# A state-space and mixture-of-experts block: a 96-row stack for the spread of B, and both norms' scales from one power

## What was changed

The stack of B and dt grows from 64 to 96 rows. The 16 rows of C, which came out of the same projection behind the stack, become its rows 64 to 79, and B's weights fill rows 80 to 95. The tables that select a row of B and project dt have zeros in the new rows, so the extra rows add nothing. Of the scales, both are now taken from the variance v of x: the first is (v + eps)^-1/2 and the second, of the two norms together, is (v(1 + eps) + eps^2)^-1/2; they are one power of eight columns, and the second norm is made from x with a bias instead of from the first norm's result. The slots of nearly all pieces are moved.

```diff
--- before.py
+++ after.py
@@ -50,7 +50,7 @@
     EPS = 1e-5
     BC = 2 * N
     PART = N + 2 * R
-    STACK = 2 * PART
+    STACK = 3 * PART
     PAIRS = E * F // P
     assert PAIRS == N and PART == BC and R + N < PART and T * P == L and L == 512
 
@@ -59,15 +59,15 @@
 
 
 
-    AT = {"yT": 5, "m": 11, "glu": 33, "fin": 36, "xT": 7, "logits": 17, "conv0": 13, "conv1": 16, "xdbl": 20,
-          "dt": 25, "z0": 38, "z1": 40, "gT": 29}
-
-    AT_ACT = {"yT": 5, "m": 11, "glu": 33, "xT": 7, "logits": 17, "conv0": 15, "conv1": 16, "xdbl": 21,
-          "dt": 25, "z0": 38, "z1": 40, "gT": 30, "xn": 4, "moe": 4, "exp": 28, "round": 29, "ln": 36,
-          "residual": 41}
-    AT_DVE = {"yz": 4, "glu": 35, "fin": 38, "stats": 3, "xT": 10, "gates": 22, "xc0": 16, "xc1": 21, "bc": 24,
-          "z0": 40, "z1": 41, "dt": 41}
-    AT_POOL = {"norm": 1, "chosen": 20, "rest": 31, "sum": 36}
+    AT = {"yT": 5, "m": 13, "glu": 35, "fin": 39, "xT": 10, "logits": 20, "conv0": 16, "conv1": 19, "xdbl": 22,
+          "dt": 28, "z0": 41, "z1": 43, "gT": 32}
+
+    AT_ACT = {"yT": 5, "m": 13, "glu": 36, "xT": 12, "logits": 20, "conv0": 17, "conv1": 19, "xdbl": 23,
+          "dt": 28, "z0": 41, "z1": 45, "gT": 33, "xn": 4, "moe": 5, "exp": 31, "round": 31, "ln": 39,
+          "residual": 47}
+    AT_DVE = {"yz": 4, "glu": 38, "fin": 41, "stats": 3, "xT": 13, "gates": 24, "xc0": 21, "xc1": 23, "bc": 26,
+          "z0": 42, "z1": 44, "dt": 47}
+    AT_POOL = {"norm": 1, "chosen": 28, "rest": 34, "sum": 43}
     JOBS = {"yT": ["yT0", "yT1"], "m": ["m"], "glu": ["g1", "g0"], "fin": ["fin0", "fin1"], "xT": ["xnT", "xn2T"],
             "dt": ["dt0", "dt1"]}
     MISC = {i: [job for piece in AT if AT[piece] == i for job in JOBS.get(piece, [piece])] for i in range(3 * N)}
@@ -132,7 +132,7 @@
         ow_t = sb("ow_t", [P, H, D])
         gw_t = sb("gw_t", [P, 2, D])
         dtw_t = sb("dtw_t", [STACK, H, P], f32r)
-        xp_t = sb("xp_t", [P, H, STACK + N])
+        xp_t = sb("xp_t", [P, H, STACK])
         diag_d = sb("diag_d", [P, H, P])
         a_neg = sb("a_neg", [P, H, N])
         cb_half = sb("cb_half", [P, H])
@@ -145,11 +145,11 @@
         mv = sb("mv", [P, T, 2])
         rstd = sb("rstd", [P, 2, T])
         one_rstd = sb("one_rstd", [P, T])
-        vtmp = sb("vtmp", [P, T])
-        shift = sb("shift", [P, T])
-        minus_half = sb("minus_half", [P, T])
+        vtmp = sb("vtmp", [P, 2, T])
+        shift = sb("shift", [P, 2, T])
+        minus_half = sb("minus_half", [P, 2, T])
         minus_one = sb("minus_one", [P, T])
-        eps = sb("eps", [P, T])
+        minus_mean = sb("minus_mean", [P, T])
         xn = sb("xn", [P, T, D])
         xn2 = sb("xn2", [P, T, D])
         xres = sb("xres", [P, 2, T, D])
@@ -167,7 +167,7 @@
         gT = sb("gT", [E, L])
         bc2 = sb("bc2", [STACK, 2, L], f32r)
         rows = sb("rows", [P, L])
-        crow = rows[STACK:STACK + N]
+        crow = rows[2 * PART:2 * PART + N]
         dexp = sb("dexp", [P, H, L])
         drest = sb("rest_then_yz", [P, H, L])
         dt = sb("dt", [P, 2, H, L])
@@ -211,7 +211,7 @@
 
         rounded_ready = sem("rounded_ready")
         shift_ready = sem("shift_ready")
-        mv_ready, rstd_ready, xn_ready, xres_ready = sem("mv_ready"), sem("rstd_ready"), sem("xn_ready"), sem("xres_ready")
+        mv_ready, one_ready, xn_ready, xres_ready = sem("mv_ready"), sem("one_ready"), sem("xn_ready"), sem("xres_ready")
         gtop_ready, conv_ready, hi_ready, crow_ready = sem("gtop_ready"), sem("conv_ready"), sem("hi_ready"), sem("crow_ready")
         xn2T_full = sem("xn2T_full")
         xnT_hi = sem("xnT_hi")
@@ -346,7 +346,6 @@
             nc.gpsimd.memset(ones[:], 1.0)
             nc.gpsimd.memset(minus_half[:], -0.5)
             nc.gpsimd.memset(minus_one[:], -1.0)
-            nc.gpsimd.memset(eps[:], EPS)
             nc.gpsimd.drain()
 
             nc.gpsimd.affine_select(out=ident[:], in_=ones[:], compare_op=ALU.is_equal, fill=0.0, base=0,
@@ -357,20 +356,15 @@
                 pool.wait_ge(mv_ready, s.b + 1)
                 if s is not first_seq:
                     pool.wait_ge(xres_ready, s.b)
-                nc.gpsimd.tensor_tensor(vtmp[:], mv[:, :, 1], eps[:], ALU.add)
-                nc.gpsimd.tensor_tensor(shift[:], mv[:, :, 0], minus_one[:], ALU.mult)
+                nc.gpsimd.tensor_tensor(minus_mean[:], mv[:, :, 0], minus_one[:], ALU.mult)
+                nc.gpsimd.tensor_scalar(vtmp[:, 0], mv[:, :, 1], EPS, None, ALU.add)
+                nc.gpsimd.tensor_scalar(vtmp[:, 1], mv[:, :, 1], 1.0 + EPS, EPS * EPS, ALU.mult, ALU.add)
                 nc.gpsimd.drain()
-                nc.gpsimd.tensor_tensor(rstd[:, 0], vtmp[:], minus_half[:], ALU.pow)
+                nc.gpsimd.tensor_tensor(rstd[:], vtmp[:], minus_half[:], ALU.pow)
                 nc.gpsimd.drain()
-                nc.gpsimd.tensor_tensor(shift[:], shift[:], rstd[:, 0], ALU.mult).then_inc(shift_ready, 1)
-                nc.gpsimd.tensor_tensor(vtmp[:], mv[:, :, 1], rstd[:, 0], ALU.mult)
-                nc.gpsimd.tensor_tensor(one_rstd[:], rstd[:, 0], ones[:, 0:T], ALU.add)
-                nc.gpsimd.drain()
-                nc.gpsimd.tensor_tensor(vtmp[:], vtmp[:], rstd[:, 0], ALU.mult)
-                nc.gpsimd.drain()
-                nc.gpsimd.tensor_scalar(vtmp[:], vtmp[:], EPS, None, ALU.add)
-                nc.gpsimd.drain()
-                nc.gpsimd.tensor_tensor(rstd[:, 1], vtmp[:], minus_half[:], ALU.pow).then_inc(rstd_ready, 1)
+                nc.gpsimd.tensor_tensor(shift[:], minus_mean[:].unsqueeze(1).broadcast_to([P, 2, T]), rstd[:],
+                                        ALU.mult).then_inc(shift_ready, 1)
+                nc.gpsimd.tensor_scalar(one_rstd[:], rstd[:, 0], 1.0, None, ALU.add).then_inc(one_ready, 1)
 
             def softplus_rest(s):
 
@@ -457,19 +451,19 @@
 
                 act.wait_ge(shift_ready, s.b + 1)
                 for j in range(T):
-                    nc.scalar.activation(xn[:, j], xt[:, s.par, j], ACT.Identity, bias=shift[:, j:j + 1],
+                    nc.scalar.activation(xn[:, j], xt[:, s.par, j], ACT.Identity, bias=shift[:, 0, j:j + 1],
                                          scale=rstd[:, 0, j:j + 1])
-                nc.scalar.drain()
-                act.wait_ge(rstd_ready, s.b + 1)
                 for j in range(T):
-                    last = nc.scalar.activation(xn2[:, j], xn[:, j], ACT.Copy, scale=rstd[:, 1, j:j + 1])
+                    last = nc.scalar.activation(xn2[:, j], xt[:, s.par, j], ACT.Identity, bias=shift[:, 1, j:j + 1],
+                                                scale=rstd[:, 1, j:j + 1])
                 last.then_inc(xn_ready, 1)
 
             def residual(s):
 
+                act.wait_ge(one_ready, s.b + 1)
                 for j in range(T):
                     last = nc.scalar.activation(xres[:, s.par, j], xt[:, s.par, j], ACT.Identity,
-                                                bias=shift[:, j:j + 1], scale=one_rstd[:, j:j + 1])
+                                                bias=shift[:, 0, j:j + 1], scale=one_rstd[:, j:j + 1])
                 last.then_inc(xres_ready, 1)
 
             def front_xT(stage, now, s):
@@ -503,7 +497,7 @@
                 k = wait_filled(act, stage, now, "xdbl")
                 to_sbuf(bc2[:, s.par], ps[0:STACK, RING + k]).then_inc(hi_ready, 1)
                 act.wait_ge(c_stored, 16 * s.b + 16)
-                to_sbuf(crow, ps[STACK:STACK + N, RING + k]).then_inc(crow_ready, 1)
+                to_sbuf(crow, ps[2 * PART:2 * PART + N, RING + k]).then_inc(crow_ready, 1)
 
             def front_gT(stage, now, s):
                 k = wait_filled(act, stage, now, "gT")
@@ -583,7 +577,8 @@
                 to_sbuf(xp_t[:, :, k * PART:k * PART + N], xp_ps[:, :, R:R + N])
                 for at in (k * PART + N, k * PART + N + R):
                     to_sbuf(xp_t[:, :, at:at + R], xp_ps[:, :, 0:R])
-            to_sbuf(xp_t[:, :, STACK:STACK + N], xp_ps[:, :, R + N:R + BC])
+            to_sbuf(xp_t[:, :, 2 * PART:2 * PART + N], xp_ps[:, :, R + N:R + BC])
+            to_sbuf(xp_t[:, :, 2 * PART + N:], xp_ps[:, :, R:R + N])
             to_sbuf(sel_t[:, 0], ps[:, 6, P:P + E]).then_inc(split_hi, 1)
             front_xdbl("pro", None, first_seq)
             front_logits("pro", None)
@@ -732,7 +727,7 @@
                 dve.wait_ge(hi_ready, s.b + 1)
                 dve.wait_ge(crow_ready, s.b + 1)
                 k, _ = ring(stage, now, "xdbl")
-                nc.vector.tensor_tensor(bc2[PART:, s.par], ps[PART:STACK, RING + k], bc2[PART:, s.par],
+                nc.vector.tensor_tensor(bc2[PART:2 * PART, s.par], ps[PART:2 * PART, RING + k], bc2[PART:2 * PART, s.par],
                                         ALU.subtract).then_inc(emptied[k], 1)
 
             def front_dt(s):
@@ -937,7 +932,7 @@
                 wait_emptied(pe, stage, now, "conv1")
                 k = take(stage, now, "xdbl")
```

(2 more changed lines are left out.)

## The program it belongs to

```python
xn = layernorm(x)                                   # (x - mean) / sqrt(var + 1e-5)
# scan block, on xn
n2 = (xn - mean(xn)) * rsqrt(var(xn) + 1e-5) * ln_g + ln_b
xp, z = split(n2 @ in_proj_w.T)                     # 256 + 256 channels
xc = silu(causal_conv4(xp) + conv_b)
dt, Bm, Cm = split(xc @ x_proj_w.T)                 # 8 + 16 + 16 values per row
dt = softplus(dt @ dt_proj_w.T + dt_proj_b)
h_t = exp(dt * A) * h_(t-1) + (dt * xc) * Bm        # 256 channels x 16 states
y = (sum over states of h * Cm + xc * D) * silu(z)
m = gelu(y @ out_proj_w.T);  g = m @ glu_w.T + glu_b
attn = g[:128] * sigmoid(g[128:]) + xn
# mixture, on xn: the 4 best of 32 gates are kept
gates = sigmoid(xn @ expert_sel.T)
ffn = sum over experts of (relu(xn @ keys) * gate) @ values
out = x + attn + ffn
```

## Where the time went without the edit

| What | Value |
|---|---|
| median of 3 runs | 1292.02 us (1284.52 to 1294.93) |
| the profiled execution | 1290.3 us, span 1288.5 us |
| TensorE (PE) busy | 1145.2 us, 89% |
| TensorE weight loads (PEld) busy | 742.3 us, 58% |
| VectorE (DVE) busy | 1089.6 us, 85% |
| ScalarE (ACT) busy | 901.8 us, 70% |
| GpSimd (POOL) busy | 1106.4 us, 86% |
| mean granted TensorE clock | 0.966 of full speed |
| a steady sequence, by the chain of waits | 602.43 to 679.20 us, the start of the same line (L1000) in two sequences |
| the engine that the chain follows in it | PE to 640.11 us, ACT to 656.02 us, DVE to 678.66 us, with short exceptions |

### One profiled run, no edit

The page is one execution under the profiler, slowest core; times in us unless marked ns, Lnnn a source line. Parts: engine busy times, 40 slices in busy tenths (PEclk is TensorE's granted clock), DMA queues, the critical chain, the costliest instruction groups (busy, mean ns, idle before and its releaser), DMA issues.

```text
span 1288.5 us, 18268 instructions
## 1 busy us (share of the span) xinstructions
PE 1145.2 (89%) x5299; PEld 742.3 (58%) x5299; DVE 1089.6 (85%) x1086; ACT 901.8 (70%) x1471; POOL 1106.4 (86%) x729
## 2 busy tenths in 40 slices
PE   5498998989999898998989999798998989899886
PEld 4265655656566565655656566565655656565554
DVE  4488888888888888889888889888889898889894
ACT  4667786776867768686776867677786766867562
POOL 1489889798998989889898998989889898988994
PEclk9598998999989999999999999999999999999999
DMA  4243334343333434334343343343334343443441
GB/s 93 76 127 112 111 107 131 99 148 100 110 119 113 121 114 122 108 117 128 102 142 105 117 131 101 114 131 116 112 103 130 110 139 99 120 126 112 128 131 49
DMA packets 78328, 147.45 MB, mean 114 GB/s; under 512 B 9467, under 2 KB 27843, under 8 KB 78275
## 3 DMA queue, kind: packets, MB, share of 16 engines
q1 hardware_dynamic: 78274, 146.92, 37.7%
HBM read 141.12 MB, written 5.77 MB: 114 GB/s over the span
## 4 chain that ended last, share of the span: by engine, by line
PE 47%; DVE 20%; ACT 17%; issue 9%; POOL 4%; DVEq 1%; DMA 1%; ACTq 0%; POOLq 0%; SPq 0%
DVE h L869 11%; PE ps L884 11%; PE ps L897 8%; PE ps L1014 8%; PE ps L924 7%; ACT dA L605 4%; PE ps L1023 4%; ACT relu_s L663 4%; PE ps L1000 3%; DVE dtu L741 2%; DVE ps L863 2%; DVE ps L860 2%; PE ps L940 2%; PE ps L971 2%; POOL hC L443 2%
## 5 line engine op out<-in xcount | busy, mean ns | idle before, releaser
L443 POOL TENSOR_TENSOR hC<-h,Cs 128x1024 f32<-128x1024 f32 x256 | 607.8, 2374 | 76.2 <-DVE h L869 55.2
L869 DVE TENSOR_TENSOR_SCAN h<-dA,ps 128x1024 f32<-128x1024 f32 x256 | 584.8, 2284 | 46.0 <-POOL hC L443 15.1
L605 ACT ACTIVATE dA<-dt,a_neg 128x511 f32<-128x511 f32 x512 | 340.3, 715 | 60.3 <-DVE h L869 45.6
L395 POOL TENSOR_TENSOR hg<-relu_s,Gs 128x512 f32<-128x512 f32 x256 | 340.7, 1331 | 0.0
L884 PE MATMUL ps<-ident,hC 128*128 128x128 f32 x2062 | 289.4, 285 | 22.0 <-POOL hC L443 15.2
L1014 PE MATMUL ps<-hg,val_sb 128*128 128x512 f32 x512 | 269.9, 609 | 14.3 <-POOL hg L395 14.3
L884 PEld LDWEIGHTS ps<-ident,hC 128*128 128x128 f32 x2062 | 232.2, 144 | 83.3 <-issue 60.9
L663 ACT ACTIVATE relu_s<-ps 128x512 f32<-128x512 f32 x256 | 151.5, 592 | 155.8 <-PE ps L897 155.4
L897 PE MATMUL ps<-xnT,key_t 128*128 128x512 f32 x768 | 250.0, 435 | 9.4 <-DVE outb L762 9.4
L1023 PE MATMUL ps<-bc,pick_b 64*128 64x512 f32 x256 | 127.9, 499 | 55.8 <-DVE h L869 55.8
L1023 PEld LDWEIGHTS ps<-bc,pick_b 64*128 64x128 f32 x256 | 47.1, 184 | 217.2 <-DVE h L869 121.1
(11 more groups left out here) (115 smaller groups left out, 1215.7 us busy)
## 6 DMA issues: line engine op xcount, KB each, us to landing
Cs<-c_rows SPq DMA_DIRECT2D x128, 512.0 KB, 3.7
Gs<-g_rows SPq DMA_DIRECT2D x256, 256.0 KB, 4.1
xt<-in_L_attn_x_dram SPq DMA_DIRECT2D x16, 256.0 KB, 3.9
out_dram<-outb SPq DMA_DIRECT2D x16, 256.0 KB, 3.8
g_rows<-gT SPq DMA_DIRECT2D x16, 64.0 KB, 1.6
c_rows<-rows SPq DMA_DIRECT2D x16, 32.0 KB, 1.6
hC<-in_L_attn_in_proj_w_dram SPq DMA_DIRECT2D x1, 256.0 KB, 3.0
hC<-n_L_attn_out_proj_w_dram SPq DMA_DIRECT2D x1, 128.0 KB
```

Of the source, the lines that this page charges most:

```text
L395: nc.gpsimd.tensor_tensor(hg[:, i % 4], relu_s[:, i % 4], Gs[:, i // 2 % 2, i % 2], ALU.mult).then_inc(hg_ready, 1)
L443: nc.gpsimd.tensor_tensor(hC[:, i % 4], h[:, i % 2], c_row, ALU.mult).then_inc(hc_ready, 1)
L605: last = nc.scalar.activation(dA[:, i % 2, hh, 1:L], dt[:, s.par, hh, 1:L], ACT.Exp, scale=a_neg[:, hh, i:i + 1])
L869: nc.vector.tensor_tensor_scan(h[:, i % 2].rearrange("p h t -> p (h t)"), dA[:, i % 2].rearrange("p h t -> p (h t)"), ps[:, low:low + 2].r ...
```

## Forecast, written ahead of the run

TensorE was taken to lead the first 38 us of a 76.8 us sequence, VectorE and GpSimd limiting the fall; 2.3 plus 0.4 us made 2.7 us, times 15 sequences 40 us off 1292: 1252 us, range 1225 to 1282.

## Measured

The kernel now needs 3.5% less time.

The changed kernel took 1244.38 us (median of 4 runs, 1243.04 to 1246.08), beside 1290.95 us for the kernel before in the same comparison: a ratio of 0.9645, with a 95% interval of 0.9602 to 0.9688. It is faster by 3.6%.

A forecast was written before the change was run, and what follows sets the result against it.

The forecast's parts named there:

- loads would be hidden at 96 rows: TensorE, spread of B: at 96 rows treated like full-height products, weight loads hidden, about 0.19 us less per product.
- the 0.19 us forecast for the spread itself: Spread of B on TensorE: about 0.19 us less each, for 16 spreads and two dt products per sequence.
- The stack's share: TensorE stretch of a sequence: 2.3 us from about ten spreads and two dt products, 0.4 us from earlier issue.
- VectorE and GpSimd as the limit: Busy 68 and 69 us per sequence, these two engines limit how far the period can fall.
- the norms are small: GpSimd loses some 0.6 us of small operations and drains; ScalarE's second norm 0.36 us more; both called small.
- the small operations and their drains go: GpSimd's one power of eight columns instead of two of four: if time goes by columns, only some 0.6 us goes.
- the slots keep the work: Moved slots of the pieces on all engines: the work stays the same; no gain counted.
- the forecast gain of 40 us: Whole kernel: 2.7 us of each 76.8 us sequence, times 15 sequences, off 1292 us.
- The rival of 1307 us: Loads stay serial at 96 rows; later dt and residual slots crowd sequence ends, 1 us each time; slower given 0.06.

## Afterwards

### Why the prediction was right, and which steps of it were not

**The main cause** is the height of the spread of B. With 64 contracted rows it stood among products of 128 rows. At each change between 64 and 128 rows, the next weight load waited for the running product to end. With 96 rows the spread went from 0.42 to 0.24 us on the chain, and the eight transposes behind it from 1.02 to 0.88 us. The stack alone, on the kernel before, gave 1260.37 us, 24.5 us less (ratio 0.9798). With everything else of the change in place and the spread put back to 64 rows, the kernel took 1289.82 us, a ratio of 1.0021 to the kernel before: without it, the rest gains nothing.

**That loads would be hidden at 96 rows** was right, and the 0.19 us forecast for the spread itself was measured as 0.18. That the cost comes from the change between 64 and 128 rows is shown by the 64-row spread issued twice in a row: 0.43 us for the first, 0.23 us for the second, whose load ran under the first. The Trainium skill states in "TensorEngine Tiling (Array Packing)", Key Properties, that "Changing tiling mode (not just tile) drains the TensorE". The trace agrees, if a plain 64-row product is such a mode, which that sentence does not say: 0.76 us without a load ahead of the first 64-row product, none ahead of the second. Between 96 and 128 rows, which also differ, no wait showed.

**The stack's share was mis-sized.** The prediction gave it 2.7 us a sequence, 40 us in all. Alone it gives 77.15 - 75.25 = 1.9 us a sequence by the means (1.6 us beside the usual 76.8 us of the kernel before), 24.5 us in all. The prediction's sum took the price of the spread for about ten spreads and two products of dt while TensorE leads; a steady sequence of the kernel before has eight spreads and one product of dt on its chain. It left out the 0.14 us saved in the transposes behind each spread. And it let the chain stay where it was: with the stack alone VectorE holds 45% of the chain and TensorE 23%, where it had been 20% and 47%, and only three spreads of a sequence are left on it. The spared time beyond that point was given back in waits. TensorE, VectorE and GpSimd are busy 86 to 88% there. The prediction named VectorE and GpSimd as the limit but did not put them into its sum.

**That the norms are small** was wrong in effect. On the slots of before they bring nothing (1263.36 us with the stack, against 1260.37 us for the stack alone). On the new slots they bring 12.8 us by the times (1257.18 us for stack and slots with the old norms, 1244.38 us for the whole change) and 1.5% by the ratios (0.9792 to 0.9645). With the new slots and the old norms, GpSimd's step from the norms to its next product was on the chain in seven of 13 sequences. The new norms shortened it from 4.04 to 3.08 us, and the sequences at the same granted clock from 74.7 to 73.8 us. The rest of the difference lies in longer sequences of 75.4 us at a mean granted clock of 0.98, six of 13 against two; why there are fewer is open. With the old slots it was the other way round: the old norms were not on the chain and the new ones were, since the first scale came 2.71 us after the step's start instead of 1.66. The prediction did say that the small operations and their drains go (the power of eight columns took 1.67 us against 1.02 and 1.04 for two of four). It failed by judging the step by its size and not by whether it would be on the path once TensorE was faster.

**That the slots keep the work** is true of the work and wrong of the time. Alone they cost 1% (1297.28 us, ratio 1.0095). On the stack alone they give nothing (1257.18 against 1260.37 us, ratios 0.9792 and 0.9798). On stack and new norms they give 19 us by the times (1263.36 to 1244.38 us) and 1.8% by the ratios (0.9823 to 0.9645). So that the forecast gain of 40 us came near the measured 46.6 us is in part luck: 24.5 us are the stack's, and some 20 us, which the prediction did not have, come only with the three parts together. The rival of 1307 us, that the loads stay serial at 96 rows and the later slots crowd the end of a sequence, did not happen.

**What stays open** is which of the moved slots counts. With stack, new norms and the old slots, moving dt*xc alone (1261.9 us), GpSimd's step with the chosen gates alone (1260.26 us) or both (1266.61 us) left the time of 1263.36 us as it was, or made it longer. The wait for the gates that vanished came back as a longer wait for the scan. Other slots were not tried one by one. The share of the norms is read from the chains; no run isolated GpSimd's step by itself.

### What to carry to other kernels

A product with a small contracted dimension among full-height ones can cost more than its columns: look at the weight loads before and behind it, and if both wait, fill its operands with zero rows; here 96 rows beside 128 were enough. Where several engines are nearly as busy as the one that leads, the price of an operation spared is only an upper bound. Here the change paid in full only together with cheaper norms and other slots, and a small step that was off the path came onto it.

### What the runs showed of the hardware that was not expected

- The wait for a change between 64 and 128 rows is also paid on the way out: behind a 64-row product eight transposes took 1.02 us, behind a 96-row one 0.88 us.
- dt*xc on VectorE, two operands in SBUF, took 1.23 us in the first sequence, with GpSimd idle beside it, then 2.45 us before the change, 2.83 us with the stack alone and 1.46 us in the changed kernel. The last three ended 1.1 us after the GpSimd product that was running when they started (hC); what differs is how much of that product was left. Before the change, then after it (start, us):

```profile
658.49 2.35 POOL L443 TENSOR_TENSOR hC<-h,Cs 128x1024 f32<-128x1024 f32 x1
659.49 2.44 DVE L741 TENSOR_TENSOR dtu<-dt,xc 128x1024 f32<-128x1024 f32 x1
```

```profile
639.21 2.36 POOL L437 TENSOR_TENSOR hC<-h,Cs 128x1024 f32<-128x1024 f32 x1
641.17 1.48 DVE L736 TENSOR_TENSOR dtu<-dt,xc 128x1024 f32<-128x1024 f32 x1
```

  The next GpSimd product (hg) started while dt*xc ran and took 2.3 us instead of 1.27, before the change as after it. The Trainium skill says in "SBUF — State Buffer", in the section on SBUF's two separate sides, that a VectorE operation with two SBUF inputs and a GpSimd operation that reads SBUF share a port pair, which whichever starts first holds for its whole instruction while the other blocks. The trace agrees with these numbers.
- GpSimd's power of 128x8 took 1.67 us, of 128x4 1.02 us: its time does not double with the columns.
